# Ending the reading of a two-layer convolution with chunks of the left half instead of pieces of the upper half

## The chip, the cores and the metric

One Trainium2 chip, all 8 cores, each with its own two channels and without communication. The metric is device time in microseconds of the slowest core. Below, PE is TensorE, DVE VectorE, ACT ScalarE, POOL GpSimd and SP SyncE, which here issues every DMA.

## The reference

x is (1, 16, 2048, 2048), float32. Two layers of the same kind follow each other:

```
x = x + conv_L0(group_norm(x))      # 8 groups of two channels
x = x + conv_L1(group_norm(x))
```

`group_norm` takes mean and variance over the whole of both channels of a group, the part above the diagonal too. `conv` is depthwise, 6 x 11 taps; its input and its output are masked to the lower triangle (row >= column). So the upper triangle of x counts in layer 0's statistics and otherwise passes to the output unchanged, while only the lower triangle is convolved. A core holds one group.

## The kernel before, in words

**Layout.** The lower triangle of a channel is cut into 16 chunks `q` of 128 columns. A chunk is 8 tiles of `256 - 16q` words (and 2 words of padding each) on 128 partitions, so chunk 0 is the largest (1032 KB) and chunk 15 the smallest (72 KB). The upper triangle is stored as 8 dense pieces of 1023.5 KB per channel, 16 in all ("upper pieces" 0 to 15 below). Chunks 5 to 15 of both channels are the early ones (22 chunks, `EARLY`), chunks 0 to 4 the late or left ones (10 chunks, `LATE`).

**Reading.** `first_order()` writes down the order in which SP issues the 32 chunks and 16 pieces. The early chunks come at the pace at which PE can use them and the rest fills in between: late chunks first, and pieces alternate with them once more than `UPS_AFTER_LOWS` are left; the list ends with pieces 8 to 15, one chunk behind the first of them. A piece goes into one of four buffers `big`; piece n waits (L497's issue) until piece n-4 is counted. `FIRST` is that order, 34.9 MB.

**What is done to what was read.** A chunk is shifted by ACT (L634), its diagonal strip masked by POOL (L555, and an edge copied for early chunks), then counted by DVE in `bn_stats` slices of up to 512 words (L762). Pieces need no shift: DVE counts twelve of them directly, ACT sums pieces 5, 7, 9 and 11 (L621). `COUNT_ORDER` is DVE's order: by planned landing, a chunk 8 us later than a piece; DVE works strictly in that order. `ACT_FIRST` is ACT's: shifts, sums, and the copies "out" of the early convolutions from PSUM to SBUF (L613).

**PE meanwhile** convolves the early chunks raw in float32 (L1013), 19 of the 22; a chunk with q <= 7 takes four of the eight PSUM banks, so the chunk two later waits for its "out".

**The statistics.** When all but pieces 14 and 15 are counted (after piece 13), DVE aggregates the chunks (L771), the pieces (L772) and combines them with ACT's sums (L775 to L787, thirteen small instructions). Then it counts pieces 14 and 15, aggregates those (L792), adds them (L793 to L796), and PE adds over partitions with a matmul on ones (L1146). This matmul stands in PE's order ahead of the last three early chunks, which cover the scalar chain and the weight and input splitting (L902 is the split's second half) that follow on DVE and ACT.

**Layer 0, late chunks, and the forms.** PE then convolves the late chunks in split float16, channel 0 then channel 1 (12 steps). DVE ends a step with L922, which PE waits for two steps on. Between these, DVE makes the "forms" of the 22 early chunks: scale the raw convolution (L927) and add a copy of x shifted by five columns (L933), which SP loads again from HBM as `xs` (L513). The forms of `xs` share the space of buffers 2 and 3 as a ring: the first ten loads wait for all counting (`NBN`), form 10 waits for form 4 to be mixed, form 12 for 8, forms 14 and 15 for 12, form 16 for 14, forms 17 and 18 for 15.

**The upper half's output** is 16 copies HBM to HBM (`store_upper`, L517). SP issues four ahead of form 10's load, one ahead of each of form 11, 13, 15 and 17's (eight so far, `UPPER_B`), and the last eight behind the output of layer-1 steps 1 to 8.

**Layer 1** convolves all 32 chunks, writes each through one of three stages (L709 and L983, then POOL, then SP at L529); a stage is filled again once its output has landed.

Of the kernel before, what the change touches and what calls it, by code (L numbers as in the profile page):

```python
# [12 lines left out]
AX = mybir.AxisListType  # L13
# [6 lines left out]
EPS = 1e-5  # L20
P = 128
# [11 lines left out]
N_GROUP = CPG * H * W  # L33
# [46 lines left out]
LOW = "low"  # L80
UP = "up"


def first_order():
    late, ups = list(LATE), list(range(NUP))
    rest = []
    while late:
        rest.append((LOW, late.pop(0)))
        if len(ups) > UPS_AFTER_LOWS:
            rest.append((UP, ups.pop(0)))  # L90
    rest += [(UP, n) for n in ups]
# [23 lines left out]
    for item in rest + last:  # L115
# [8 lines left out]
assert FIRST[-UP_LAST:] == [(UP, n) for n in range(NUP - UP_LAST, NUP)]  # L124
# [13 lines left out]
def pieces_of(words):  # L140
# [10 lines left out]
NUP1 = NUP - UP_LAST - len(UPS_SUMMED)
UP1_PIECES = NUP1 * UP_PER
UP2_PIECES = UP_LAST * UP_PER
NBN = LOW_PIECES + UP1_PIECES + UP2_PIECES
# [113 lines left out]
def conv_kernel(nc, xl, xu, xs, w_bands, cst, cst16, out_l, out_u):  # L268
    nc.disable_value_cache = True
    ctx = ExitStack()  # L270
    with ctx:
# [39 lines left out]
        AG_LOW, AG_UP1, AG_UP2 = col(2), col(2), col(2)  # L311
        DEV1, DEV2, MSQ0, MSQ1, MSQ2 = col(), col(), col(), col(), col()
# [19 lines left out]
        def chunk(ch, q):  # L332
            return store[ch][:, CHUNK_AT[q]:CHUNK_AT[q + 1]]
# [147 lines left out]
        def _(sp):  # L481
# [45 lines left out]
            for s, (ch, q) in enumerate(STEPS1):  # L527
# [188 lines left out]
        def _(dve):  # L716
# [28 lines left out]
            n_low = n_up = 0  # L745
            lows_seen = ups_seen = 0
            for what, which in COUNT_ORDER:
                if what == LOW:
                    n = LOW_NO[which]
                    dve.wait_ge(s_masked, n + 1)  # L750
                    src, base, at = chunk(*which), 0, n_low
                    lows_seen += 1
                    if lows_seen == 10:
                        mask_convs()
                elif which in UPS_SUMMED:
                    continue
                else:
                    dve.wait_ge(s_up[which % NBIG], 16 * (which // NBIG + 1))
                    src, at = big[which % NBIG], LOW_PIECES + n_up
                    ups_seen += 1  # L760
                for a, width in pieces_of(words_of((what, which))):
                    V.bn_stats(bn[:, 6 * at:6 * at + 6], src[:, a:a + width]).then_inc(s_bn, 1)  # L762
                    at += 1
                if what == LOW:
                    n_low = at
                else:
                    n_up = at - LOW_PIECES
                if lows_seen == len(LOWS) and ups_seen == NUP1:
                    lows_seen = -1
                    dve.wait_ge(s_bn, BN_UPTO[what, which])  # L770
                    V.bn_aggr(AG_LOW, bn[:, 0:6 * LOW_PIECES])  # L771
                    link(V.bn_aggr(AG_UP1, bn[:, 6 * LOW_PIECES:6 * (LOW_PIECES + UP1_PIECES)]))  # L772
                    low_n, up1_n = LOW_COUNT / N_GROUP, NUP1 * UP_WORDS / N_GROUP
                    dve.wait_ge(s_up_sum, 2 * len(UPS_SUMMED))
                    V.tensor_reduce(SUM_UP, acc_up[:], AX.X, ALU.add)  # L775
                    V.tensor_tensor(DEV1, AG_UP1[:, 0:1], NEG_SHIFT, ALU.add)
                    V.scalar_tensor_tensor(MSQ0, AG_LOW[:, 0:1], AG_LOW[:, 0:1], AG_LOW[:, 1:2], ALU.mult, ALU.add)
                    V.tensor_scalar(SUMS[:, 0:1], AG_LOW[:, 0:1], low_n, None, ALU.mult)
                    link(V.memset(VDUM, 0.0))
                    V.scalar_tensor_tensor(MSQ1, DEV1, DEV1, AG_UP1[:, 1:2], ALU.mult, ALU.add)  # L780
                    V.tensor_scalar(SUMS[:, 1:2], MSQ0, low_n, None, ALU.mult)
                    V.scalar_tensor_tensor(SUMS[:, 2:3], DEV1, up1_n, SUMS[:, 0:1], ALU.mult, ALU.add)
                    link(V.memset(VDUM, 0.0))
                    V.scalar_tensor_tensor(SUMS[:, 2:3], SUM_UP[:, 0:1], 1.0 / N_GROUP, SUMS[:, 2:3], ALU.mult, ALU.add)
                    link(V.scalar_tensor_tensor(SUMS[:, 3:4], MSQ1, up1_n, SUMS[:, 1:2], ALU.mult, ALU.add))
                    link(V.scalar_tensor_tensor(SUMS[:, 3:4], SUM_UP[:, 1:2], 1.0 / N_GROUP, SUMS[:, 3:4], ALU.mult, ALU.add))
                    link(V.tensor_scalar(SUMS[:, 3:4], SUMS[:, 3:4], EPS / P, None, ALU.add))  # L787
# [505 lines left out]
```

## Time and profile before

| | |
|---|---|
| median of 3 runs | 423.99 us (423.16 to 424.33) |
| the profiled execution's own time | 425.2 us |
| its span, slowest core (core 0) | 423.4 us |
| spans of the eight cores | 420.3 to 423.4 us |
| PE / DVE / ACT / POOL busy | 398.7 / 225.4 / 196.3 / 55.6 us |
| moved by DMA | 80.15 MB, mean 189 GB/s |

The span runs from the first to the last instruction of a core; 1.8 us of the execution lie around it. PE is busy for 94% of it, so the time outside PE's work is some 25 us, and each wait of PE has a name in the view of waits. The 40 slices of the page show the DMA engines full (tenths of 9) through the first 11 slices, to about 116 us, which is the reading.

### The profile page before, as it was taken

The numbers are of one execution on the slowest core, as the hardware profiler recorded it, in microseconds if no ns is written. First come the engines' busy times: TensorE is split into PE (matmuls) and PEld (weight loads), VectorE is DVE, ScalarE is ACT, GpSimd is POOL, SyncE is SP. The second block draws the span as 40 slices with busy tenths as digits, with TensorE's granted clock in tenths as the row PEclk, the third lists the DMA queues.
The fourth block names the chain that finished last, engine by engine and source line by source line (L and its number), as shares of the span: only waits on it lengthen the run. The fifth ranks groups of instructions, "written<-read, shape, count | busy, mean of one in ns | idle before, by whom it ended". The sixth has DMA issues, their size and how long they took to land.

```text
span 423.4 us, 6047 instructions; the slowest of 8 cores (420.3 to 423.4 us)
## 1 busy us (share of the span) xinstructions
PE 398.7 (94%) x2332; PEld 256.4 (61%) x2332; DVE 225.4 (53%) x460; ACT 196.3 (46%) x240; POOL 55.6 (13%) x178
## 2 busy tenths in 40 slices
PE   4999999999929999999977989999999999999996
PEld 1895758776615645565544645565556677865665
DVE  2085895828796989898467444754322311111110
ACT  2342946878505577987566534453222311111123
POOL 1220411201000064112320001000100000000001
PEclk9787999999977999999998999999999999999999
DMA  8999999999919997279872000998899983222232
GB/s 205 301 325 321 322 315 330 329 324 327 309 50 252 156 173 150 52 156 212 187 185 94 0 2 0 292 186 181 183 207 207 209 264 135 94 106 119 91 117 99
DMA packets 15804, 80.15 MB, mean 189 GB/s; under 512 B 1952, under 2 KB 4384, under 8 KB 15008
## 3 DMA queue, kind: packets, MB, share of 16 engines
q1 hardware_dynamic: 15776, 79.77, 69.5%
q8 instruction: 18, 0.29, 0.3%
q14 instruction: 10, 0.08, 0.1%
HBM read 61.94 MB, written 34.59 MB: 228 GB/s over the span
## 4 chain that ended last, share of the span: by engine, by line
PE 73%; DMA 10%; DVE 9%; ACT 3%; issue 3%; SPq 0%; POOL 0%; POOLq 0%; ACTq 0%; DVEq 0%
PE psum L1013 68%; DMA big<-xs 6%; DVE bn L762 3%; DMA big<-xu 3%; PE psum L1164 2%; PE psum L1075 2%; DMA store<-xl 2%; PE psum L1134 1%; DVE big L902 1%; ACT junk L621 1%; DVE store L922 1%; DVE store L902 1%; ACT store L665 0%; ACT big L665 0%; ACT store L634 0%
## 5 line engine op out<-in xcount | busy, mean ns | idle before, releaser
L1013 PE MATMUL psum<-store,wparts 128*128 128x384 f16 (+36 forms) x1512 | 217.3, 304 | 4.7 <-DVE store L922 2.4
L1013 PEld LDWEIGHTS psum<-store,wparts 128*128 128x128 f16 x1512 | 136.7, 97 | 82.6 <-issue 7.0
L1013 PE MATMUL psum<-store,bands 128*128 128x384 f32 (+23 forms) x384 | 118.8, 459 | 5.0 <-POOL store L555 5.0
L1013 PEld LDWEIGHTS psum<-store,bands 128*128 128x128 f32 x384 | 72.5, 202 | 38.4 <-issue 14.0
L762 DVE BATCH_NORM_STATS2 bn<-store 128x6 f32<-128x512 f32 (+4 forms) x88 | 43.7, 564 | 18.3 <-POOL store L555 18.1
L709 ACT ACTIVATE big<-psum,sc 128x512 f32<-128x512 f32 (+13 forms) x21 | 17.4, 828 | 76.7 <-PE psum L1013 75.9
L983 DVE TENSOR_SCALAR big<-psum,sc 128x896 f32<-128x896 f32 (+11 forms) x16 | 15.4, 960 | 61.4 <-PE psum L1013 61.4
L634 ACT ACTIVATE store<-store,sc 128x128 f32<-128x128 f32 (+15 forms) x32 | 36.8, 1193 | 10.9 <-DMA store<-xl 10.9
L762 DVE BATCH_NORM_STATS2 bn<-big 128x6 f32<-128x512 f32 (+1 forms) x48 | 29.5, 680 | 22.6 <-DMA big<-xu 22.5
L613 ACT ACTIVATE store<-psum 128x128 f32<-128x128 f32 (+10 forms) x22 | 17.5, 802 | 40.7 <-PE psum L1013 33.5
L1013 PE MATMUL psum<-big,wparts 128*128 128x504 f16 (+5 forms) x162 | 33.3, 351 | 1.3 <-DVE store L902 1.3
L709 ACT ACTIVATE edges<-psum,sc 128x384 f32<-128x384 f32 (+9 forms) x11 | 9.4, 855 | 43.6 <-PE psum L1013 37.9
L988 DVE SCALAR_TENSOR_TENSOR store<-store,sc 128x1408 f16<-128x1408 f32 (+10 forms) x22 | 21.4, 1015 | 10.4 <-POOL store L599 6.9
L933 DVE SCALAR_TENSOR_TENSOR store<-store,big 128x128 f32<-128x128 f32 (+10 forms) x22 | 20.8, 963 | 9.9 <-DMA big<-xs 8.1
L655 ACT ACTIVATE junk<-store,sc 128x128 bf16<-128x128 f32 (+10 forms) x22 | 20.5, 932 | 11.2 <-DVE store L933 9.7
L983 DVE TENSOR_SCALAR edges<-psum,sc 128x1024 f32<-128x1024 f32 (+7 forms) x8 | 8.1, 1010 | 32.6 <-PE psum L1013 29.3
L1013 PEld LDWEIGHTS psum<-big,wparts 128*128 128x128 f16 x162 | 15.6, 97 | 15.8 <-DVE store L902 1.6
L555 POOL TENSOR_TENSOR store<-store,cst 128x128 f32<-128x128 f32 x32 | 13.5, 423 | 78.5 <-ACT store L634 78.4
L922 DVE SCALAR_TENSOR_TENSOR store<-psum,sc,store 128x1920 f16<-128x1920 f32 (+3 forms) x8 | 16.1, 2016 | 8.5 <-ACT junk L655 8.5
L713 ACT ACTIVATE store<-store,sc 128x1408 f16<-128x1408 f32 (+10 forms) x22 | 19.2, 923 | 0.0
L655 ACT ACTIVATE junk<-psum,sc 128x256 bf16<-128x256 f32 (+5 forms) x12 | 18.4, 1530 | 0.0
L685 ACT ACTIVATE store<-psum,sc 128x1920 f16<-128x1920 f32 (+3 forms) x8 | 13.5, 1690 | 8.9 <-DVE psum L916 8.9
(189 smaller groups left out, 271.9 us busy)
## 6 DMA issues: line engine op xcount, KB each, us to landing
big<-xu SPq DMA_DIRECT2D x16, 1023.5 KB, 23.0
out_u<-xu SPq DMA_DIRECT2D x16, 1023.5 KB, 17.4
store<-xl SPq DMA_DIRECT2D x2, 1032.0 KB, 12.4
store<-xl SPq DMA_DIRECT2D x2, 968.0 KB, 25.5
store<-xl SPq DMA_DIRECT2D x2, 904.0 KB, 26.8
out_l<-big SPq DMA_DIRECT2D x2, 896.0 KB, 13.8
store<-xl SPq DMA_DIRECT2D x2, 840.0 KB, 28.8
store<-xl SPq DMA_DIRECT2D x2, 776.0 KB, 29.3
```

Source lines behind the costliest of these rows:

```text
L555: G.tensor_tensor(strip, strip, mask_x, ALU.mult).then_inc(s_masked, 1)
L613: A.activation(raw_of(ch, q), early_ps(k), ACT.Identity).then_inc(s_raw, 1)
L634: A.activation(x, x, ACT.Identity, bias=NEG_SHIFT).then_inc(s_shifted, 1)
L655: return A.activation(o, src, ACT.Square, scale=scale, accum_out=slot(1))
L709: A.activation(tiled(out_stage(s))[:, 0:n], ps1(s)[:, 0:n], ACT.Identity, scale=KS1[ch], bias=OB[ch]).then_inc(s_out_a, 1)
L713: A.activation(parts(*SPLITS[k])[0][:, :, PAD:], raw_of(*SPLITS[k]), ACT.Identity, scale=SZ).then_inc(s_fhi, 1)
L762: V.bn_stats(bn[:, 6 * at:6 * at + 6], src[:, a:a + width]).then_inc(s_bn, 1)
L922: V.scalar_tensor_tensor(lo[:, :, PAD:], ps0(k), ZSM[ch] if q < 0 else ZS[ch], hi[:, :, PAD:], ALU.mult, ALU.subtract).then_inc(s_zlo, 1)
L933: V.scalar_tensor_tensor(raw_of(ch, q), raw_of(ch, q), 1.0, tiled(form_of(k)), ALU.mult, ALU.add, accum_out=form_sums[:, ch, at:at + 1]).t ...
L983: V.tensor_scalar(tiled(out_stage(s))[:, n:], ps1(s)[:, n:], KS1[ch], OB[ch], ALU.mult, ALU.add).then_inc(s_out_v, 1)
L988: V.scalar_tensor_tensor(lo[:, :, PAD:], raw_of(*SPLITS[k]), SZ, hi[:, :, PAD:], ALU.mult, ALU.subtract).then_inc(s_flo, 1)
L1013: ins = T.matmul(out[:, t:t + cnt, o:o + width], wt, src[:, :, p0:p0 + width], start=b not in seen, stop=last_of[b] == n)
```

## The change

The reading's order is new. For the first six late chunks two pieces go ahead of each, for the last four one piece does, so chunks and pieces alternate to the end. The order now ends: piece 13, chunk 2 of channel 1, piece 14, chunk 3, piece 15, chunk 4 of channel 1 (776 KB). The order among the early chunks is as it was. DVE counts all but that last chunk, piece 15 and chunk 3 the last of them, then aggregates and combines, then counts the last chunk and adds it. The "out" copies stand 5 us later in ACT's order (`OUT_LAG_US`). The combining behind the two aggregations is the same thirteen instructions. Six upper copies are issued ahead of form 10's load, none among the later loads, and ten behind layer-1 steps 1 to 10.

```diff
-UP_LAST = 2
-UPS_AFTER_LOWS = 8
+UPS_IN_PAIRS = 6
+OUT_LAG_US = 6.0
     while late:
+        for _ in range(2 if len(late) > len(LATE) - UPS_IN_PAIRS else 1):
+            rest.append((UP, ups.pop(0)))
         rest.append((LOW, late.pop(0)))
-        if len(ups) > UPS_AFTER_LOWS:
-            rest.append((UP, ups.pop(0)))
-    rest += [(UP, n) for n in ups]
-    rest, last = [i for i in rest if i[0] == LOW or i[1] < NUP - UP_LAST], [(UP, n) for n in range(NUP - UP_LAST, NUP)]
...
-COUNT_ORDER = sorted(FIRST[:-UP_LAST], key=lambda i: LOADED_AT[i] + (COUNT_LAG_US if i[0] == LOW else 0)) + FIRST[-UP_LAST:]
+COUNT_ORDER = sorted(FIRST[:-1], key=lambda i: LOADED_AT[i] + (COUNT_LAG_US if i[0] == LOW else 0)) + [LAST]
-                                        + [(EARLY_AT[k] + 1, ("out", k)) for k in range(NE - STATS_BEFORE)], key=lambda e: e[0])]
+                                        + [(EARLY_AT[k] + OUT_LAG_US, ("out", k)) for k in range(NE - STATS_BEFORE)], key=lambda e: e[0])]
-UPPER_FIRST, UPPER_B = 4, 8
+UPPER_B = 6
             for k in range(NE):
-                if XS_AFTER[k] >= 0 and n_upper < UPPER_B:
-                    for _ in range(UPPER_FIRST if n_upper == 0 else k % 2):
-                        store_upper(n_upper)
-                        n_upper += 1
+                if n_upper == 0 and XS_AFTER[k] >= 0:
+                    for n_upper in range(1, UPPER_B + 1):
+                        store_upper(n_upper - 1)
                 load_xs(k)
...
+            dve.wait_ge(s_bn, at_up)
+            V.bn_aggr(AG_LOW, bn[:, 0:6 * at_low])
+            link(V.bn_aggr(AG_UP, bn[:, 6 * at_low:6 * at_up]))
...
+            last_n = LAST_COUNT / N_GROUP
+            dve.wait_ge(s_masked, LOW_NO[LAST[1]] + 1)
+            assert count(*LAST, at_up) == NBN
             dve.wait_ge(s_bn, NBN)
-            link(V.bn_aggr(AG_UP2, bn[:, 6 * (LOW_PIECES + UP1_PIECES):]))
-            link(V.tensor_tensor(DEV2, AG_UP2[:, 0:1], NEG_SHIFT, ALU.add))
-            V.scalar_tensor_tensor(SUMS[:, 2:3], DEV2, up2_n, SUMS[:, 2:3], ALU.mult, ALU.add)
-            link(V.scalar_tensor_tensor(MSQ2, DEV2, DEV2, AG_UP2[:, 1:2], ALU.mult, ALU.add))
-            V.scalar_tensor_tensor(SUMS[:, 3:4], MSQ2, up2_n, SUMS[:, 3:4], ALU.mult, ALU.add).then_inc(s_sums0, 1)
+            link(V.bn_aggr(AG_LAST, bn[:, 6 * at_up:]))
+            V.scalar_tensor_tensor(SUMS[:, 0:1], AG_LAST[:, 0:1], last_n, SUMS[:, 0:1], ALU.mult, ALU.add)
+            link(V.scalar_tensor_tensor(MSQ_LAST, AG_LAST[:, 0:1], AG_LAST[:, 0:1], AG_LAST[:, 1:2], ALU.mult, ALU.add))
+            V.scalar_tensor_tensor(SUMS[:, 2:3], AG_LAST[:, 0:1], last_n, SUMS[:, 2:3], ALU.mult, ALU.add)
+            V.scalar_tensor_tensor(SUMS[:, 1:2], MSQ_LAST, last_n, SUMS[:, 1:2], ALU.mult, ALU.add)
+            V.scalar_tensor_tensor(SUMS[:, 3:4], MSQ_LAST, last_n, SUMS[:, 3:4], ALU.mult, ALU.add).then_inc(s_sums0, 1)
```

## Rows read from the trace of the kernel before

**Rows 1.** Cores: span from first to last instruction, mean granted clock.
```profile
core 0: 423.4 us, clock 0.968
...
core 7: 423.2 us, clock 0.968
```

**Rows 2.** Waits of PE on core 0: total us, times, longest.
```profile
PE psum L1146 <- DVE sc L796: 8.0, 1, 8.0
...
PE psum L1013 <- DVE store L922: 2.4, 1, 2.4
PE psum L1013 <- DVE big L922: 2.3, 1, 2.3
```

**Rows 3.** Waits of PE on core 7, the same columns.
```profile
PE psum L1146 <- DVE sc L796: 10.5, 1, 10.5
...
PE psum L1013 <- DVE store L922: 2.6, 1, 2.6
```

**Rows 4.** Timeline of DVE, end of counting: start us, us, instruction, idle before.
```profile
111.17 4.92 DVE L762 BATCH_NORM_STATS2 bn<-big 128x6 f32<-128x512 f32 x8 [2.99 <-DMA big<-xu]
116.13 2.54 DVE L771 BATCH_NORM_AGGREGATE sc<-bn 128x2 f32<-128x528 f32 x1
118.58 1.18 DVE L772 BATCH_NORM_AGGREGATE sc<-bn 128x2 f32<-128x240 f32 x1
...
121.31 4.84 DVE L762 BATCH_NORM_STATS2 bn<-big 128x6 f32<-128x512 f32 x8
126.18 0.37 DVE L792 BATCH_NORM_AGGREGATE sc<-bn 128x2 f32<-128x48 f32 x1
...
127.11 0.16 DVE L796 SCALAR_TENSOR_TENSOR sc<-sc 128x1 f32<-128x1 f32 x1
```

**Rows 5.** DMA issues at 106.6 and 111.2 us (pieces 14, 15): size, us to landing.
```profile
big<-xu SPq DMA_DIRECT2D x1, 1023.5 KB, 11.2
...
big<-xu SPq DMA_DIRECT2D x1, 1023.5 KB, 8.8
```

**Rows 6.** Stretches on core 0: busy by engine, then granted clock, DMA share, GB/s.
```profile
80.00:90.00 10.00, 10.00 (x44) 7.53 (x43) 6.04 (x11) 6.44 (x6) 1.17 (x3) 1.00 0.99 331
100.00:112.00 12.00, 12.00 (x50) 8.40 (x49) 7.06 (x15) 9.60 (x9) 0.01 (x1) 1.00 0.98 321
```

**Rows 7.** Timeline of DVE on core 1: chunks 3 and 4 of channel 1 counted.
```profile
98.41 3.93 DVE L762 BATCH_NORM_STATS2 bn<-store 128x6 f32<-128x512 f32 x8
```

**Rows 8.** Timeline of DVE: forms 15 and 17 mixed with the reloaded x.
```profile
210.81 1.49 DVE L933 SCALAR_TENSOR_TENSOR store<-store,big 128x1280 f32<-128x1280 f32 x1 [4.33 <-DMA big<-xs]
...
222.93 1.63 DVE L933 SCALAR_TENSOR_TENSOR store<-store,big 128x1408 f32<-128x1408 f32 x1 [3.74 <-DMA big<-xs]
```

**Rows 9.** DMA issues at 196.0, 196.4 and 197.3 us (form 14, copy, form 15).
```profile
big<-xs SPq DMA_DIRECT2D x1, 640.0 KB, 6.3
...
out_u<-xu SPq DMA_DIRECT2D x1, 1023.5 KB, 12.0
...
big<-xs SPq DMA_DIRECT2D x1, 640.0 KB, 13.5
```

**Rows 10.** Timeline of PE: the block behind the first stall on L922.
```profile
215.38 9.05 PE L1013 MATMUL psum<-store,wparts 128*128 128x448 f16 x54 [2.34 <-DVE big L922]
```

**Rows 11.** DMA issues at 131.1 and 133.8 us: first and fourth upper copy.
```profile
out_u<-xu SPq DMA_DIRECT2D x1, 1023.5 KB, 15.5
...
out_u<-xu SPq DMA_DIRECT2D x1, 1023.5 KB, 29.6
```

**Rows 12.** Timeline of DVE: form 10 mixed.
```profile
188.00 1.22 DVE L933 SCALAR_TENSOR_TENSOR store<-store,big 128x1024 f32<-128x1024 f32 x1
```

**Rows 13.** DMA issues at 329.6 us (copy behind layer-1 step 8) and 350.6 us (output of step 11).
```profile
out_u<-xu SPq DMA_DIRECT2D x1, 1023.5 KB, 18.0
...
out_l<-big SPq DMA_DIRECT2D x1, 704.0 KB, 3.1
```

**Rows 14.** Timeline of ACT: layer-1 step 14 out of PSUM, into step 11's stage.
```profile
367.62 0.83 ACT L709 ACTIVATE big<-psum,sc 128x576 f32<-128x576 f32 x1 [4.82 <-PE psum L1013]
```

More of the change, by code:

```diff
@@ L87, in first_order @@
     while late:
+        for _ in range(2 if len(late) > len(LATE) - UPS_IN_PAIRS else 1):
+            rest.append((UP, ups.pop(0)))
         rest.append((LOW, late.pop(0)))
-        if len(ups) > UPS_AFTER_LOWS:
-            rest.append((UP, ups.pop(0)))
-    rest += [(UP, n) for n in ups]
-    rest, last = [i for i in rest if i[0] == LOW or i[1] < NUP - UP_LAST], [(UP, n) for n in range(NUP - UP_LAST, NUP)]
+    assert not ups
     out, t_dma, t_pe = [], 0.0, 0.0
@@ L114, in first_order @@
             done.append(t_pe)
-    for item in rest + last:
+    for item in rest:
         load(item)
@@ L123 @@
 FIRST, LOADED_AT, EARLY_AT = first_order()
-assert FIRST[-UP_LAST:] == [(UP, n) for n in range(NUP - UP_LAST, NUP)]
+LAST = FIRST[-1]
+assert LAST == (LOW, LATE[-1])
 LOWS = [item[1] for item in FIRST if item[0] == LOW]
@@ L145, in words_of @@
     return UP_WORDS if item[0] == UP else TPC * (PAD + nc_of(item[1][1]))
-LOW_PIECES = sum(len(pieces_of(words_of(i))) for i in FIRST if i[0] == LOW)
-LOW_COUNT = sum(words_of(i) for i in FIRST if i[0] == LOW)
+LOW_PIECES = sum(len(pieces_of(words_of(i))) for i in FIRST[:-1] if i[0] == LOW)
+LOW_COUNT = sum(words_of(i) for i in FIRST[:-1] if i[0] == LOW)
+LAST_COUNT = words_of(LAST)
 UP_PER = len(pieces_of(UP_WORDS))
[L151 to L154, printed above, removed]
+NUP_COUNTED = NUP - len(UPS_SUMMED)
+UP_PIECES_ALL = NUP_COUNTED * UP_PER
+NBN = LOW_PIECES + UP_PIECES_ALL + len(pieces_of(LAST_COUNT))
 BN_UPTO = {}
@@ L310, in conv_kernel @@
         SH_BN, SH_AG, NEG_SHIFT = col(6), col(2), col()
-        AG_LOW, AG_UP1, AG_UP2 = col(2), col(2), col(2)
-        DEV1, DEV2, MSQ0, MSQ1, MSQ2 = col(), col(), col(), col(), col()
+        AG_LOW, AG_UP, AG_LAST = col(2), col(2), col(2)
+        DEV_UP, MSQ_LOW, MSQ_UP, MSQ_LAST = col(), col(), col(), col()
         SUM_UP = col(2)
@@ L743, in mask_convs, with count @@
                 V.memset(VDUM, 0.0).then_inc(s_mc, 1)
-            n_low = n_up = 0
-            lows_seen = ups_seen = 0
-            for what, which in COUNT_ORDER:
+            def count(what, which, at):
+                src = chunk(*which) if what == LOW else big[which % NBIG]
+                for a, width in pieces_of(words_of((what, which))):
+                    V.bn_stats(bn[:, 6 * at:6 * at + 6], src[:, a:a + width]).then_inc(s_bn, 1)
+                    at += 1
+                return at
+            at_low, at_up = 0, LOW_PIECES
+            lows_seen = 0
+            for what, which in COUNT_ORDER[:-1]:
                 if what == LOW:
-                    n = LOW_NO[which]
-                    dve.wait_ge(s_masked, n + 1)
-                    src, base, at = chunk(*which), 0, n_low
                     lows_seen += 1
@@ L754, in _ @@
                         mask_convs()
-                elif which in UPS_SUMMED:
-                    continue
-                else:
+                    dve.wait_ge(s_masked, LOW_NO[which] + 1)
+                    at_low = count(what, which, at_low)
+                elif which not in UPS_SUMMED:
                     dve.wait_ge(s_up[which % NBIG], 16 * (which // NBIG + 1))
[L759 to L787, printed above, removed]
@@ L788, in _ @@
-            assert lows_seen == -1 and n_low == LOW_PIECES and n_up == UP1_PIECES + UP2_PIECES
-            up2_n = UP_LAST * UP_WORDS / N_GROUP
-            dve.wait_ge(s_bn, NBN)
-            link(V.bn_aggr(AG_UP2, bn[:, 6 * (LOW_PIECES + UP1_PIECES):]))
-            link(V.tensor_tensor(DEV2, AG_UP2[:, 0:1], NEG_SHIFT, ALU.add))
-            V.scalar_tensor_tensor(SUMS[:, 2:3], DEV2, up2_n, SUMS[:, 2:3], ALU.mult, ALU.add)
-            link(V.scalar_tensor_tensor(MSQ2, DEV2, DEV2, AG_UP2[:, 1:2], ALU.mult, ALU.add))
@@ L796, in _ @@
-            V.scalar_tensor_tensor(SUMS[:, 3:4], MSQ2, up2_n, SUMS[:, 3:4], ALU.mult, ALU.add).then_inc(s_sums0, 1)
+                    at_up = count(what, which, at_up)
+            assert (at_low, at_up) == (LOW_PIECES, LOW_PIECES + UP_PIECES_ALL)
+            dve.wait_ge(s_bn, at_up)
+            V.bn_aggr(AG_LOW, bn[:, 0:6 * at_low])
+            link(V.bn_aggr(AG_UP, bn[:, 6 * at_low:6 * at_up]))
+            low_n, up_n = LOW_COUNT / N_GROUP, NUP_COUNTED * UP_WORDS / N_GROUP
+            dve.wait_ge(s_up_sum, 2 * len(UPS_SUMMED))
@@ new lines, in _ @@
+            V.tensor_reduce(SUM_UP, acc_up[:], AX.X, ALU.add)
+            V.tensor_tensor(DEV_UP, AG_UP[:, 0:1], NEG_SHIFT, ALU.add)
+            V.scalar_tensor_tensor(MSQ_LOW, AG_LOW[:, 0:1], AG_LOW[:, 0:1], AG_LOW[:, 1:2], ALU.mult, ALU.add)
+            V.tensor_scalar(SUMS[:, 0:1], AG_LOW[:, 0:1], low_n, None, ALU.mult)
+            link(V.memset(VDUM, 0.0))
+            V.scalar_tensor_tensor(MSQ_UP, DEV_UP, DEV_UP, AG_UP[:, 1:2], ALU.mult, ALU.add)
+            V.tensor_scalar(SUMS[:, 1:2], MSQ_LOW, low_n, None, ALU.mult)
@@ new lines, in _ @@
+            V.scalar_tensor_tensor(SUMS[:, 2:3], DEV_UP, up_n, SUMS[:, 0:1], ALU.mult, ALU.add)
+            link(V.memset(VDUM, 0.0))
+            V.scalar_tensor_tensor(SUMS[:, 2:3], SUM_UP[:, 0:1], 1.0 / N_GROUP, SUMS[:, 2:3], ALU.mult, ALU.add)
+            link(V.scalar_tensor_tensor(SUMS[:, 3:4], MSQ_UP, up_n, SUMS[:, 1:2], ALU.mult, ALU.add))
+            link(V.scalar_tensor_tensor(SUMS[:, 3:4], SUM_UP[:, 1:2], 1.0 / N_GROUP, SUMS[:, 3:4], ALU.mult, ALU.add))
+            link(V.tensor_scalar(SUMS[:, 3:4], SUMS[:, 3:4], EPS / P, None, ALU.add))
```

## The prediction

> **What bounds the kernel now.** I read the cores first: core 0 has the longest span, 423.4 us, core 7 is 0.2 us behind it [rows 1]. The slowest core makes the time, so an edit must be priced on several cores. Next the waits of PE, because PE is busy for 94% of the span and from 262 us on never waits. On core 0 it waits 8.0 us for the sums of layer 0's statistics, 2.3 and 2.4 us for L922 [rows 2]. On core 7 the first is 10.5 us, and only one of the L922 stalls is there, 2.6 us [rows 3]. The reader is to see that the change aims at two of these waits: the statistics' tail and the L922 stalls. Third, the timeline of DVE between 111 and 128 us shows what stands ahead of the sums; fourth, the DMA issues around 196 us show what stands ahead of L922.
>
> **The tail of the statistics, now.** DVE has waited until piece 12 landed at 111.17 us, counts pieces 12 and 13, aggregates and combines from 116.13 to 121.31, counts pieces 14 and 15 in 4.87 us, and adds them from 126.18 to 127.27 [rows 4]. Piece 14, issued at 106.6, lands at 118.0 and piece 15, issued at 111.2, at 120.0 [rows 5]. So the big aggregation runs while the last two pieces are still on their way, and from 111.17 on DVE, not the DMA, is late (by 1.3 us at 121.3).
>
> **The tail, after.** The same bytes are read, and the DMA engines are 98 to 99% busy at 321 to 331 GB/s now [rows 6], so I let the last item land when it does now, at 120.0. The last is chunk 4 of channel 1, 1552 words x 512 B = 0.795 MB, 2.5 us at 321 GB/s, so piece 15, just ahead of it, lands at 117.5; piece 14 now landed 2.0 us ahead of the last, which gives 118.0. I take 117.7, with 116.5 and 118.2 as ends. What DVE counts ahead of it is piece 14 and chunk 2: piece 14 stands 1.91 MB ahead of piece 15 and lands 5.9 us earlier, near 111.8, and eight slices of 0.6 us [rows 4] end near 116.7, so DVE waits for piece 15. Then, in series on DVE:
> - piece 15: half of 4.84 less overlap, 2.4 us [rows 4];
> - chunk 3 (1680 words), half and a little more of 3.93 for both chunks: 2.0 us [rows 7]. It has been ready since about 117, but stands behind piece 15 in the order;
> - aggregation and combining: 5.2 us from start to start of what follows. The chunks' part covers 504 words in place of 528 (2.54 us), the pieces' part 288 in place of 240 (1.18 us): +0.1 in sum, 5.3 us [rows 4];
> - the last chunk, the rest of 3.93: 1.9 us [rows 7]. It lands at 120.0 and DVE wants it at 127.4, so shift and mask on ACT and POOL, behind nothing else there, have 7 us and are hidden;
> - its aggregation and five small instructions in three linked groups where there were four: 0.9 us for 1.1 [rows 4].
>
> Sum 117.7 + 12.5 = 130.2, against 127.27 now: **3.0 us later** (ends: 1.7 from 116.5, and 3.4 from 118.2). The one chunk in the last step saves 3 us of counting and combining there, but the aggregation of 5.3 us, which started when piece 13 was counted, now starts when everything but 2.5 us of reading is counted. All that follows (PE's matmul on ones, roots, scales, splitting up to L902) hangs on the sums by a chain of its own, so PE shifts by the whole 3.0 us.
>
> At a landing, row and rule differ a little: piece 15 landed only 2.0 us behind piece 14 [rows 5], though its bytes take 3.3 us at 321 GB/s, so a landing trails its bytes by an amount that varies by over 1 us. The Trainium skill ("DMA: Bandwidth & Descriptors", Anatomy of one DMA) gives a DMA about 2.0 us beside its data, most of it the write receipt; by that figure, as an estimate, piece 15 lands at about 117 and the tail comes 2.3 us later instead of 3.0. The sum goes by the rows.
>
> **The rest of the reading.** Two pieces go ahead of each of the first six left chunks, so pieces follow each other at longer distances towards the end: piece 15 needs piece 11's buffer, and between the two stand 7.4 MB, 23 us of reading. No load is late for its buffer. ACT's "out" copies stand later in its order; the tightest is that of early chunk 13, which I find 2 us ahead of the PE block that needs its banks. If it is late PE slips, but PE waits 8.0 us for the sums anyway [rows 2], so up to that nothing is paid: cost 0, and 1 for 1 beyond 8 + 3 us of cover.
>
> **The reloads of x.** SP issues form 14's load at 196.0, an upper copy at 196.4, form 15's load at 197.3. Form 14 lands after 6.3 us, the copy after 12.0, form 15 only after 13.5, at 210.8 [rows 9]. DVE could have taken it at 206.5 and waits 4.33 us; the same happens to form 17 behind the next copy, 3.74 us [rows 8]. Each time L922 is queued behind the waiting instruction on DVE, and PE waits for L922: 2.34 us before 215.38 [rows 10], then 2.4. Without the copies form 15's load follows form 14's: 202.3 + 640 KB at 321 GB/s = 204.3, 2.2 us before 206.5. DVE mixes it to 208.0, L922 ends at about 211.0, PE comes at 213.0. Form 16, issued at 205.5, lands at about 210.7, just in time; form 17 is issued at 208.1 and is there at 213.5, wanted at 215.7. The next L922 ends near 220.3, PE comes at 213.0 + 9.05 = 222.1 [rows 10]. **Both stalls go**: 4.7 us on core 0, 2.6 us on core 7 [rows 2, 3]; over the eight cores the same two lines of the view run from 2.3 to 4.7, mean 3.5. Ends: nothing to 4.7. What is late next is nothing until the second statistics, where the chain stays as it is.
>
> **The first batch** has six copies for four. Four landed at 146.6 to 163.4, 5.6 us each [rows 11], so the sixth lands at 174.6. Form 10's load, issued at 162.8, now queues behind it and lands near 176.6; it is wanted at 188.0 [rows 12]: hidden by 11 us. SP's two more issues cost 1 us where it waits anyway.
>
> **Ten copies at the end for eight.** The last of the eight lands at 347.6; two more, at 5.6 to 6.5 us each, put outputs behind them: the output of step 11, issued at 350.6, lands not after 3.1 us [rows 13] but near 365. Step 14 fills that stage at 367.6 [rows 14]: 2.6 us to spare, and PE's second PSUM half gives 4.8 us more. Cost 0; about 1 us per us beyond 7.
>
> **The sum.** By core: core 0 423.4 + 3.0 - 4.7 = 421.7; core 7 423.2 + 3.0 - 2.6 = 423.6. The mean core gains 0.5 us (3.5 - 3.0). The cores' spread is partly chance, so for the slowest I take a change of -0.2: span 423.2, with the 1.8 us around it 425.0 for the profiled execution's 425.2. On the scale of the medians, 423.99 - 0.2 = **423.8**.
>
> **Rivals.** About 0.3% (1.3 us) is what a measurement of this kernel can tell from no change.
> 1. *Tail nearly free* (faster). The reading ends earlier, as the last four pieces no longer wait for buffers, and piece 15 lands at its early end. For it: the rate fell from 331 to 321 GB/s when the queue got short [rows 6], 0.6 us over 20 us. Against: the engines stayed 98% busy. Tail +1.5, reloads -3.6 on the slowest core: 423.99 - 2.1 = 421.9. Chance 0.27.
> 2. *The copies were not what held the reloads* (slower). If the loads of 640 and 704 KB are late by the ring (form 16 is issued only when 14 is mixed, 17 after 15), or six copies in one batch back up further than 11 us, both L922 stalls stay and the tail's 3.0 us is paid in full: 427.0. It decides from the point where form 15 lands after 208.5 (206.5 and the 2 us by which L922 would be early). Against: form 14, with a copy only behind it, took 6.3 us [rows 9]. Chance 0.13.
> 3. *One stall of the two stays* (slower): form 16 or 17 comes 3 us late. +3.0 - 1.2: 425.8. Chance 0.12.
> 4. *The output stages run out*, ten copies put step 14's output 3 us behind its slack: 426.8. Against: a copy ahead of step 11's output would have to take 12 us. Chance 0.04.
>
> **How the numbers follow.** The forecast has 0.44, and its own range is 422.2 to 425.4 (tail 1.7 to 3.4, reloads 2.3 to 4.7, slowest core by chance). Faster: rival 1 mostly (0.24) and the forecast's low edge (0.06), 0.30. Slower: rivals 2 to 4 (0.27) less what of rival 3 stays within 0.3% (0.03), 0.24. Same: 0.46. Range 421.2 to 426.8: it leaves out the far part of rival 1 and half of rival 2.
>
> **What would show it.** In the profile after: L1146 starts at about 130.4 on core 0, and PE's wait for it is about 11 us; the aggregation starts at about 122 and not 116; no wait of L933 on xs above 1 us and no wait of PE on L922; PE has no new wait behind 340 us. The forecast is wrong if the aggregation starts before 120 (piece 15 early or not waited for), if PE waits for L922 although no copy is between the loads, or if a later wait of PE takes the place of these.

## The result and the profile after

| | before | after |
|---|---|---|
| median | 423.81 us | 421.99 us |
| ratio, with its 95% interval | | 0.9947 (0.9928 to 0.9966) |
| the profiled execution's own time | 425.2 us | 420.9 us |
| longest span | 423.4 us (core 0) | 419.1 us (core 0) |
| PE / DVE / ACT / POOL busy | 398.7 / 225.4 / 196.3 / 55.6 us | 395.5 / 224.9 / 197.0 / 58.5 us |

The change makes the kernel faster by 0.5%, some 2.2 us. Two of the six executions after, 457 and 467 us, in which the cores of one die ran at a lower clock, stand in the median but not in the ratio; the other four have a median of 421.84 us. The time lies inside the range that was given, but "no change that can be told" was forecast as likeliest, and it is not what came. The two profiled executions differ by 4.3 us, twice what the medians do; how that comes about is told under the repeat below.

The waits of PE on core 0 of the kernel after, all that are over 1 us (total us, times, longest):

```profile
PE psum L1144 <- DVE sc L794: 11.7, 1, 11.7
PE psum L1011 <- POOL store L554: 4.8, 1, 4.8
PE psum L1011 <- DVE store L900: 1.5, 1, 1.5
PE psum L1151 <- DVE sc L937: 1.3, 1, 1.3
PE psum L1059 <- DVE junk L724: 1.2, 1, 1.2
```

The wait for the sums, 8.0 us in [rows 2], is 11.7 us, and both waits on L922 (L920 now) are gone. None of the other seven cores has one either. The other four were there before with 5.0, 1.3, 1.3 and 1.2 us.

DVE on core 0 after, the end of the counting (start us, us, instruction, idle before it), which answers to [rows 4]; then the forms 14 to 17, which answer to [rows 8]:

```profile
117.03 2.47 DVE L747 BATCH_NORM_STATS2 bn<-big 128x6 f32<-128x512 f32 x4 [1.58 <-DMA big<-xu]
119.42 2.07 DVE L747 BATCH_NORM_STATS2 bn<-store 128x6 f32<-128x512 f32 x4
121.52 2.43 DVE L767 BATCH_NORM_AGGREGATE sc<-bn 128x2 f32<-128x504 f32 x1
123.87 1.40 DVE L768 BATCH_NORM_AGGREGATE sc<-bn 128x2 f32<-128x288 f32 x1
...
126.80 1.95 DVE L747 BATCH_NORM_STATS2 bn<-store 128x6 f32<-128x512 f32 x4
128.79 0.26 DVE L789 BATCH_NORM_AGGREGATE sc<-bn 128x2 f32<-128x24 f32 x1
...
129.56 0.15 DVE L794 SCALAR_TENSOR_TENSOR sc<-sc 128x1 f32<-128x1 f32 x1
...
206.50 1.48 DVE L931 SCALAR_TENSOR_TENSOR store<-store,big 128x1280 f32<-128x1280 f32 x1
...
208.84 1.48 DVE L931 SCALAR_TENSOR_TENSOR store<-store,big 128x1280 f32<-128x1280 f32 x1
...
210.91 2.34 DVE L920 SCALAR_TENSOR_TENSOR big<-psum,sc,big 128x2048 f16<-128x2048 f32 x1
213.17 1.61 DVE L931 SCALAR_TENSOR_TENSOR store<-store,big 128x1408 f32<-128x1408 f32 x1
...
217.80 1.62 DVE L931 SCALAR_TENSOR_TENSOR store<-store,big 128x1408 f32<-128x1408 f32 x1
```

DVE now waits for piece 15, counts it and chunk 3, aggregates at 121.5 (116.1 before), and ends with one chunk at 129.7, 2.4 us later than before. No form waits for its reload.

**Where the time went.** Three points cut the span of each core: the start of PE's matmul on ones for layer 0's sums, the same for layer 1's, and the end. Between the first two, the waits on L922 stand apart. Means over the eight cores, in us, of every profiled kernel below; the last column is what the cores had read by 100 us:

| | to layer 0's sums | to layer 1's sums, less L922 waits | L922 waits | to the end | MB by 100 us |
|---|---|---|---|---|---|
| before | 128.0 | 118.2 | 3.5 | 172.5 | 30.69 |
| after | 129.2 | 116.8 | 0 | 172.5 | 31.26 |
| copies alone | 128.0 | 116.8 | 0 | 172.5 | 30.70 |
| order alone | 130.9 | 118.1 | 2.1 | 172.5 | 30.72 |
| no copy at form 15 | 128.2 | 117.8 | 2.9 | 172.5 | 30.68 |
| copies, 1 piece last | 129.0 | 116.8 | 0 | 172.5 | 30.69 |
| copies, 4 pieces last | 126.2 | 116.8 | 0 | 172.5 | 30.68 |
| copies, early aggregation | 124.8 | 116.8 | 0 | 172.5 | 30.62 |
| after, "out" lag 1 us | 131.3 | 116.8 | 0 | 172.5 | 30.67 |
| after, once more | 131.4 | 116.8 | 0 | 172.5 | 30.63 |

In the first profile of after the statistics cost only 1.15 us, and the middle gained 4.9 us where 3.5 were forecast. Two questions followed: is the tail really that cheap (rival 1), and where do 1.5 us of the middle come from that are no wait on L922?

### The profile page after: what moved, and what is told of

Read it like the earlier page. It is cut to its first block, busy times and chain, and to the rows that moved or that the text cites. A ratio compares the mean times of both kernels' runs of the same rounds, so it can differ in the third digit from the quotient of the medians.

```text
span 419.1 us, 6047 instructions; the slowest of 8 cores (417.5 to 419.1 us)
## 1 busy us (share of the span) xinstructions
PE 395.5 (94%) x2332; PEld 255.4 (61%) x2332; DVE 224.9 (54%) x461; ACT 197.0 (47%) x240; POOL 58.5 (14%) x178
## 4 chain that ended last, share of the span: by engine, by line
PE 62%; DMA 22%; DVE 8%; ACT 4%; SPq 2%; issue 2%; POOLq 0%; POOL 0%; ACTq 0%; DVEq 0%
PE psum L1011 58%; DMA big<-xu 22%; DVE bn L747 3%; PE psum L1162 2%; ACT junk L620 2%; SPq L488 1%; PE psum L1132 1%; DVE big L900 1%; DVE store L900 1%; ACT store L664 0%; ACT big L664 0%; ACT store L684 0%; ACT junk L654 0%; DVE sc L768 0%; SPq L497 0%
## 5 line engine op out<-in xcount | busy, mean ns | idle before, releaser
L1011 PE MATMUL psum<-store,bands 128*128 128x384 f32 (+23 forms) x384 | 116.5, 452 | 4.8 <-POOL store L554 4.8
L1011 PEld LDWEIGHTS psum<-store,bands 128*128 128x128 f32 x384 | 71.5, 199 | 37.4 <-issue 13.4
L554 POOL TENSOR_TENSOR store<-store,cst 128x128 f32<-128x128 f32 x32 | 13.5, 422 | 99.4 <-ACT store L633 99.4
L920 DVE SCALAR_TENSOR_TENSOR store<-psum,sc,store 128x1920 f16<-128x1920 f32 (+3 forms) x8 | 16.1, 2017 | 8.8 <-ACT junk L654 8.8
L620 ACT ACTIVATE junk<-big,sc 128x2047 bf16<-128x2047 f32 x8 | 16.0, 2004 | 9.3 <-DMA big<-xu 9.2
## 6 DMA issues: line engine op xcount, KB each, us to landing
out_l<-big SPq DMA_DIRECT2D x2, 896.0 KB, 13.5
```

The source lines that it names most:

```text
L620: A.activation(junk[:, 0:UP_WORDS], big[n % NBIG][:, 0:UP_WORDS], func, bias=NEG_SHIFT, accum_out=acc_up[:, k, m:m + 1]).then_inc(s_up_sum, 1)
L920: V.scalar_tensor_tensor(lo[:, :, PAD:], ps0(k), ZSM[ch] if q < 0 else ZS[ch], hi[:, :, PAD:], ALU.mult, ALU.subtract).then_inc(s_zlo, 1)
L1011: ins = T.matmul(out[:, t:t + cnt, o:o + width], wt, src[:, :, p0:p0 + width], start=b not in seen, stop=last_of[b] == n)
```

## Experiments

### Each half of the change by itself

Copies alone is the kernel before with

```diff
-                if XS_AFTER[k] >= 0 and n_upper < UPPER_B:
-                    for _ in range(UPPER_FIRST if n_upper == 0 else k % 2):
-                        store_upper(n_upper)
-                        n_upper += 1
+                if n_upper == 0 and XS_AFTER[k] >= 0:
+                    for n_upper in range(1, UPPER_B + 1):
+                        store_upper(n_upper - 1)
```

and `UPPER_B = 6`. Order alone is the kernel after with the old loop and `UPPER_FIRST, UPPER_B = 4, 8`.

> The kernel before with the change's distribution of upper copies alone (six ahead of form 10's load, none later, ten at the end); reading and statistics as before. Theory: the whole gain is here. From the sums' matmul of layer 0 to that of layer 1 every core takes 116.8 us where it took 121.7 in the mean (the stalls on L922, mean 3.5, and some 1.5 us of slower matmuls after them), while the sums come as before, 128.0 in the mean. Time 423.8 - 4.9 = 418.9 us, ratio about 0.988, so faster than the full change. Rival: the order of reading and the copies need each other (the reloads are relieved because the reading ended earlier); then the stalls stay in part and the ratio is 0.994 to 1.0.

> The changed kernel with the old distribution of upper copies (four, one ahead of forms 11, 13, 15, 17, eight at the end); reading and statistics of the change. Theory: the statistics' tail costs 1 to 3 us (sums at about 129.2 in the mean for 128.0), the stalls on L922 come back with the slower matmuls behind them: ratio 1.003 to 1.005. Second question, why the tail cost 1.2 us and not 3.0: the order itself reads faster (312.6 MB-tenths, that is 31.26 MB by 100 us in the mean of the cores for 30.69 before), theory 'order'; then this kernel shows 31.2 MB again. Rival 'chance': the rate belongs to the execution, and this kernel may show anything between 30.6 and 31.3 and a tail of up to 3 us.

Copies alone: 0.989 (0.9866 to 0.9914). Order alone: 1.0065 (1.0046 to 1.0084). Their product is 0.9954, and the whole change measured 0.9947, and 0.9936 (0.9917 to 0.9955) when run once more at the end: as far as these intervals tell, the halves add. The waits of PE in copies alone, on its slowest core (core 1):

```profile
PE psum L1145 <- DVE sc L795: 10.0, 1, 10.0
PE psum L1012 <- POOL store L554: 5.1, 1, 5.1
PE psum L1152 <- DVE sc L938: 1.3, 1, 1.3
```

and the DMA issues between 195 and 212 us on its core 0 (size, median us to landing):

```profile
big<-xs SPq DMA_DIRECT2D x2, 704.0 KB, 4.9
big<-xs SPq DMA_DIRECT2D x2, 640.0 KB, 4.6
```

Forms 14 to 17 land 3.8 to 5.7 us after issue (the view gives the median of each two), where 13.5 stood in [rows 9] behind a copy, and no wait on L922 is left. Order alone on its slowest core (core 4), waits of PE, then DVE:

```profile
PE psum L1145 <- DVE sc L795: 13.5, 1, 13.5
...
PE psum L1012 <- DVE store L921: 2.5, 1, 2.5
```

```profile
119.97 2.47 DVE L748 BATCH_NORM_STATS2 bn<-big 128x6 f32<-128x512 f32 x4 [0.69 <-DMA big<-xu]
...
124.46 2.43 DVE L768 BATCH_NORM_AGGREGATE sc<-bn 128x2 f32<-128x504 f32 x1
...
131.73 0.26 DVE L790 BATCH_NORM_AGGREGATE sc<-bn 128x2 f32<-128x24 f32 x1
```

The order costs 2.9 us at the sums (130.9 for 128.0) and some 2.8 us of time. The L922 stalls, left in, were shorter in this profile, 2.1 us for 3.5, but that is one execution: over all six the mean core's span is 425.0 us against 422.1 for the kernel before, 2.8 us more, where the profiled one has 423.7. So the price of the statistics was right, and rival 1 falls: the first profile's 1.15 us is not what the order costs.

### The same kernel again, and its "out" lag

```diff
-OUT_LAG_US = 6.0
+OUT_LAG_US = 1.0
```

> The changed kernel with the out copies of the early convolutions at their old place in ACT's order (OUT_LAG_US = 1). Theory (step of the prediction priced at 0): any lateness of ACT in the reading is covered by PE's wait for the sums, so the same time as the changed kernel within 0.2%. Rival: with the lag at 1, ACT waits for PE in front of shifts that are ready, chunks are counted later and SP gets buffers later; sums 1 us or more later, 0.3% slower.

> The changed kernel once more, beside the others on one chip. Theory 'chance' for the rate of reading: it had 31.26 MB by 100 us in its first profile, order_only with the same order 30.72; so this profile may show anything from 30.6 to 31.3, with the sums' matmul between 129 and 131 in the mean accordingly. Rival: with the new distribution of copies the reading of the same order is faster for a reason of its own; then 31.2 or more again. From sums to sums 116.75 us on all cores either way. Ratio 0.994.

Lag 1 gave 0.9933 (0.9915 to 0.9951), the unchanged kernel 0.9936 (0.9917 to 0.9955): the lag neither costs nor brings. DVE in the repeat of after, slowest core (core 7):

```profile
119.35 2.47 DVE L747 BATCH_NORM_STATS2 bn<-big 128x6 f32<-128x512 f32 x4 [1.44 <-DMA big<-xu]
...
123.84 2.43 DVE L767 BATCH_NORM_AGGREGATE sc<-bn 128x2 f32<-128x504 f32 x1
...
131.88 0.15 DVE L794 SCALAR_TENSOR_TENSOR sc<-sc 128x1 f32<-128x1 f32 x1
```

Line by line it is the first profile, 2.3 us later: piece 15 is counted from 119.35 instead of 117.03, and from there to L794 it is 12.5 us in both (each on its slowest core; the means over the cores are 2.3 us apart too). What differs is the reading. The cores of the first profile had read 31.26 MB by 100 us; those of the nine other profiles, whatever their order, 30.62 to 30.72. Two per cent of 100 us is 2 us.

This faster reading is not the chance of one execution. From the sums to the end a core of this kernel takes 289.3 us (116.8 + 172.5), so the mean span of its cores tells when the sums came. It was 418.4 to 419.0 us in each of the four executions that the first ratio rests on, which puts the sums at 129.1 to 129.7, and 420.1 to 420.7 us in each of the five of the repeat, sums at 130.8 to 131.4. The kernel before moved with it: its median was 423.8 us in the first measurement and 425.8 and 425.9 in the two later ones. So all of the first measurement was some 2 us shorter, with either kernel; whether the chip or something else made it so, the record does not show. The profile of before is not of that kind: its 425.2 us lie above all six executions of its measurement (423.16 to 424.69) and among the later ones. That is why the tail's 1.15 us is no price of the order (a profile that read sooner was set against one that did not), and it accounts for the 4.3 us between the two profiled times: 2.0 us between the medians, 1.4 us by which the profile of before stood above its own, and 0.9 us by which that of after stood below 421.84.

### One copy moved

```diff
-                    for _ in range(UPPER_FIRST if n_upper == 0 else k % 2):
+                    for _ in range(UPPER_FIRST if n_upper == 0 else k % 2 * (k != 15)):
```

> The kernel before without the upper copy ahead of form 15's load alone (it moves to the end). Theory: each copy makes the stall of the load behind it: PE's wait for 'big L922' goes, the wait for 'store L922' behind form 17 stays at 1 to 2.6 us; from sums to sums 118 to 120 us. Rival (the reload ring, not the copy, is late): both waits stay. On the clock: if the second stall alone is followed by slower matmuls, the net (sums to sums less stalls) stays near 118.6 on the cores that showed it before; if it was the first or their sum, it falls to 116.8.

The copy did not go to the end, as was meant: the loop still issues eight copies among the loads, so the one left out ahead of form 15's load comes ahead of form 19's (issued at 210.8 us on core 0). One execution: 426.2 us, where the kernel before had a median of 425.8. The stall on L922 behind form 15 is gone, as expected, but the other grew. Waits of PE and DVE's forms 16 and 17 on core 0:

```profile
PE psum L1146 <- DVE sc L796: 9.3, 1, 9.3
...
PE psum L1013 <- DVE store L922: 4.9, 1, 4.9
```

```profile
214.66 1.62 DVE L933 SCALAR_TENSOR_TENSOR store<-store,big 128x1408 f32<-128x1408 f32 x1 [2.47 <-DMA big<-xs]
...
224.26 1.63 DVE L933 SCALAR_TENSOR_TENSOR store<-store,big 128x1408 f32<-128x1408 f32 x1 [5.70 <-DMA big<-xs]
```

and the DMA issues at 207.3 and 209.3 us (the copy, form 17):

```profile
out_u<-xu SPq DMA_DIRECT2D x1, 1023.5 KB, 12.7
...
big<-xs SPq DMA_DIRECT2D x1, 704.0 KB, 14.9
```

The load behind the copy at form 17 takes 14.9 us on core 0, issued 2.0 us behind the copy; before it was issued 6.3 us behind and took 10.6 (7.2 us on core 1, where PE never waits for L922). Over the cores the stalls came to 2.9 us for 3.5: the expectation that the first would go and the second stay at 1 to 2.6 us held for the first only. It did not grow because the load behind the copy got slower: counted from the issue of the copy ahead of it, form 17's load landed after 16.9 us on core 0 in both kernels (206.0 to 222.9 before, 207.3 to 224.2 here). With the first stall gone PE comes for the step sooner, and the load does not: on core 0 the second stall grew by 2.5 us, and the first had been 2.3. So with one copy moved on, most of the waiting moves to the next stall; with none between the loads it is gone (copies alone). The Trainium skill ("DMA: Bandwidth & Descriptors", Queues, rings and completion order) says that an SDMA engine consumes the descriptors of a ring in order; the trace agrees, with 14.9 us behind a copy for form 17's 704 KB and 5.7 us without one (copies alone, core 0).

This run also shows where the rest of the middle lies. By core, wait on L922 and the stretch between the two sums less this wait:

| core | 0 | 1 | 2 | 3 | 4 | 5 | 6 | 7 |
|---|---|---|---|---|---|---|---|---|
| L922 wait, us | 4.9 | 0 | 2.9 | 3.7 | 1.0 | 4.9 | 2.0 | 3.4 |
| stretch less wait, us | 118.3 | 116.8 | 118.6 | 118.6 | 117.0 | 118.3 | 117.0 | 118.4 |

Cores that waited 2.9 us or more lost another 1.5 to 1.9 us somewhere else; the three others lost at most 0.2. Each of these five has one dip of the granted clock after 227 us, before layer 1's sums; the three others have none there. The kernel before shows the same, and where. Windows of its core 0 (busy us and count of PE, PEld, DVE, ACT, POOL; granted clock, DMA share, GB/s):

```profile
223.00:228.00 5.00, 2.59 (x16) 1.44 (x15) 4.96 (x8) 1.78 (x3) 0.00 (x0) 0.93 0.38 125
228.00:233.00 5.00, 5.00 (x26) 2.71 (x25) 2.60 (x6) 4.88 (x7) 0.00 (x0) 0.73 0.13 51
```

of its core 1:

```profile
228.00:233.00 5.00, 5.00 (x34) 3.01 (x33) 2.60 (x5) 4.77 (x7) 0.00 (x0) 1.00 0.00 0
```

and of core 0 after:

```profile
228.00:233.00 5.00, 5.00 (x35) 3.12 (x34) 2.39 (x3) 2.85 (x6) 0.00 (x0) 1.00 0.00 0
```

On core 0 before, PE stood still for 2.4 us in the first window, and in the next it was busy throughout but did 26 matmuls where it does 34 or 35: the granted clock was 0.73, so for part of this window TensorE ran at the lower of its two levels, 1.2 and not 2.4 GHz. Eight of 34 matmuls in 5 us are 1.2 us. On core 1, whose second wait was 1.5 us, the clock stayed at 1.00, and its stretch less waits is 117.1 us against core 0's 118.8. Core 3 is like core 1; the six others have one such dip each and stretches of 118.4 to 118.8 us. On core 5 the dip came behind the first of its two waits, so its price stands in one row of PE's timeline:

```profile
215.91 10.63 PE L1013 MATMUL psum<-store,wparts 128*128 128x448 f16 x54 [2.28 <-DVE big L922]
```

The same 54 matmuls took 9.05 us on core 0, at a granted clock of 1.00 behind a wait of 2.34 us [rows 10]: 1.6 us more. In every kernel without these waits the stretch is 116.8 us.

### How much should stand in the last step

Both are copies alone with one number changed (`UP_LAST`, 2 before), so that one piece, or four, are counted after the aggregation.

> copies_only with UP_LAST = 1: the order of reading stays as before the change, but the big aggregation waits until piece 14 is counted and only piece 15 is counted behind it. Theory: it is the late start of the aggregation and its combining (5.2 us) that made the tail 2.9 us later in order_only, not the order of reading. Piece 14 lands at 118.0, is counted by 120.5, aggregation and combining end at 125.7, piece 15 takes 2.4 and the adding 1.1: sums' matmul at 129.4 to 130.5 in the mean for 128.0 in copies_only, time up by 1.4 to 2.4 us against copies_only. Rival: a short last step is a gain and the chunks in the order were the loss; then it comes at 127.0 or earlier.

> The kernel before with the change's copies and UP_LAST = 4: the order of reading stays, but the big aggregation stands ahead of counting pieces 12 to 15, not only 14 and 15. Theory: DVE idles before piece 12 lands (3 us on core 0), the aggregation of 3.7 us and its combining fit there, and then four pieces at 2.4 us follow from about 113.5, with piece 15 landing at 120: sums at 124.5 to 125.5 for 128.0 in the mean, time 2.5 to 3.5 us below copies_only, about 416 us. Rival: the combining waits for ACT's sum of piece 11 (done at 111.2 to 113.7), the four pieces end 2.4 us after piece 15 has landed at the earliest, and the gain is 1 us or less.

One piece: 0.9913 (0.9887 to 0.994), sums 1.0 us later than in copies alone, at 129.0, a little less than the 129.4 to 130.5 expected. Four: 0.9818 (0.9797 to 0.984), sums 1.9 us earlier. DVE with one piece last, on its slowest core:

```profile
119.17 2.47 DVE L761 BATCH_NORM_STATS2 bn<-big 128x6 f32<-128x512 f32 x4 [1.23 <-DMA big<-xu]
121.68 2.54 DVE L770 BATCH_NORM_AGGREGATE sc<-bn 128x2 f32<-128x528 f32 x1
...
126.96 2.47 DVE L761 BATCH_NORM_STATS2 bn<-big 128x6 f32<-128x512 f32 x4
```

and with four:

```profile
106.93 2.47 DVE L761 BATCH_NORM_STATS2 bn<-big 128x6 f32<-128x512 f32 x4 [4.37 <-DMA big<-xu]
...
111.09 2.54 DVE L770 BATCH_NORM_AGGREGATE sc<-bn 128x2 f32<-128x528 f32 x1
...
116.06 9.59 DVE L761 BATCH_NORM_STATS2 bn<-big 128x6 f32<-128x512 f32 x16
125.68 0.59 DVE L791 BATCH_NORM_AGGREGATE sc<-bn 128x2 f32<-128x96 f32 x1
```

With one, the same series as in the changed kernel: a landing, its counting, 5.3 us of aggregation and combining, a short last step. But it costs 1.0 us and the new order 2.9, so the late start of the aggregation alone is a third of the price. In the mean of the cores the aggregation starts at 116.7 us before, at 120.1 with one piece last, and at 122.6 to 123.1 in the new order (order alone and the repeat), where 2.1 us of counting chunk 3 stand behind the landing as well. With four the 5.3 us run while pieces 12 to 15 are read. It fell short of the 124.5 to 125.5 us expected at the sums, with 126.2: DVE sat idle for 4.4 us before piece 10, and afterwards all 9.6 us of counting stood in a row.

So the idle time was in the wrong place. The last version, copies alone otherwise, fills it: the chunks and the pieces landed so far are aggregated as soon as the last chunk is counted, pieces 10 and 12 to 15 come after, and the combining stands behind piece 13.

```diff
-COUNT_ORDER = sorted(FIRST[:-UP_LAST], key=lambda i: LOADED_AT[i] + (COUNT_LAG_US if i[0] == LOW else 0)) + FIRST[-UP_LAST:]
+LATE_UPS = (10, 12, 13, 14, 15)
+_counted = sorted(FIRST, key=lambda i: LOADED_AT[i] + (COUNT_LAG_US if i[0] == LOW else 0))
+COUNT_ORDER = [i for i in _counted if i[0] == LOW or i[1] not in LATE_UPS] + [(UP, n) for n in LATE_UPS]
...
                     link(V.bn_aggr(AG_UP1, bn[:, 6 * LOW_PIECES:6 * (LOW_PIECES + UP1_PIECES)]))
+                if (what, which) == (UP, 13):
                     low_n, up1_n = LOW_COUNT / N_GROUP, NUP1 * UP_WORDS / N_GROUP
```

> copies_only with the aggregation taken apart: the chunks and seven pieces are aggregated as soon as the last chunk is counted (about 102 to 106 us, where DVE waited for piece 10), then pieces 10, 12 and 13 are counted, the combining with ACT's sums follows, then pieces 14 and 15. Theory: DVE has slack ahead of piece 12 and none behind it, so the 3.7 us of aggregation leave the tail altogether: behind piece 15 (lands at 119 to 120) remain its count of 2.4, an aggregation of 0.7 and 0.7 of adding, sums' matmul at 124.0 to 124.8 in the mean for 126.2 in last4, about 2 us less time. Rival: piece 14's load waits until piece 10 is counted, which is now behind the aggregation; the reading ends later by what that costs and the gain is eaten.

0.9797 (0.9776 to 0.9818), 417.2 us, sums at 124.8 us. Waits of PE and DVE on its slowest core (core 5, 414.9 us):

```profile
PE psum L1148 <- DVE sc L798: 6.9, 1, 6.9
```

```profile
104.42 2.54 DVE L772 BATCH_NORM_AGGREGATE sc<-bn 128x2 f32<-128x528 f32 x1
106.88 0.86 DVE L773 BATCH_NORM_AGGREGATE sc<-bn 128x2 f32<-128x168 f32 x1
107.77 2.47 DVE L763 BATCH_NORM_STATS2 bn<-big 128x6 f32<-128x512 f32 x4
...
119.15 4.86 DVE L763 BATCH_NORM_STATS2 bn<-big 128x6 f32<-128x512 f32 x8 [1.41 <-DMA big<-xu]
124.04 0.70 DVE L794 BATCH_NORM_AGGREGATE sc<-bn 128x2 f32<-128x120 f32 x1
```

The aggregation starts at 104.4, and at 119.15 DVE waits for the last pieces: now the reading is late and not DVE. The rival, a reading that ends later, did not come: piece 15 landed at 120.7 us in the mean of the cores, at 120.5 in copies alone. This version is 2.0% faster than the kernel before and beats the changed one too (0.9797 against 0.9936, both measured beside the same kernel before). Against four pieces last 2 us were expected and some 1 us came (417.2 for 418.6); the intervals overlap, and only the sums (124.8 and 126.2 us) put it ahead.

## Why the prediction was right and wrong

- **The tail, 3.0 us later (1.7 to 3.4): right in size.** Three profiles of this order gave 2.9, 3.3 and 3.4 us against 128.0, the first one, whose reading was ahead, 1.15. The last bytes landed at 120.0 to 120.5 us in the mean of the cores, 120.35 before, as was assumed. On core 0 the aggregation starts at 121.1 to 122.9 us where about 122 was said, and PE's wait is 10.7 to 12.2 us where about 11 was said. A small slip: piece 14, issued at 106.6 and landed after 11.2 us [rows 5], was there at 117.8, not 118.0. The Trainium skill ("DMA: Bandwidth & Descriptors", Anatomy of one DMA) gives the time beside the data as about 2.0 us, fitted for DMAs that GpSimd issues; here SP issues them all. The estimate drawn from it, piece 15 at about 117, does not follow: with the same 2.0 us behind both, the last two landings stand as far apart as their bytes, 2.5 us, so 117.5, and a tail of 2.8. In the traces they stand 1.9 to 2.0 us apart, and piece 15 landed at 116.3 in the first profile and at 118.1 to 118.6 in the three others.
- **Both L922 stalls go: right; their worth was the term that was sized wrong.** It was sized at 3.5 us for the mean core, the length of PE's waits. It measured 4.9 (copies alone, all cores). The missing 1.5 us is the granted clock behind one of the stalls, and it was in the trace of before: the windows from 223 us show 0.93 and 0.73, and the sum had no term for it. A wait was priced by its length alone.
- **The slowest core: wrong too.** Core 7 was given 2.6 us for its one stall and so a small loss (423.6 for 423.2). Its stretch less waits is 118.6 us, 1.8 us above the 116.8 without a stall, so the copies were worth 4.4 us there. The forecast then took -0.2 us for the slowest core, less than the mean core's -0.5. It came the other way round. In the last measurement the mean core's span went from 421.8 to 420.4 us, a gain of 1.4 (the table gives 4.9 less 3.4), and the slowest core's from 424.2 to 421.5, a gain of 2.7. The distance between the two shrank from 2.4 to 1.0 us, and no term of the sum had that. What shrinks it is open: with copies alone it went only from 2.0 to 1.9, with order alone it stayed at 2.0.
- **First batch hidden by 11 us: right.** In copies alone form 10's load landed at 176.7 us on core 0, where 176.6 was worked out. In the changed kernel it landed at 181.5 and was wanted at 190.4, so 9 us were left. On every kernel with six copies in the batch the two sums stand 116.8 us apart.
- **Ten copies at the end cost 0: right, but not by the working.** The waits of ACT on output stages on core 0 after:

```profile
354.77 0.89 ACT L708 ACTIVATE edges<-psum,sc 128x640 f32<-128x640 f32 x1 [8.90 <-DMA out_l<-edges]
360.41 0.88 ACT L708 ACTIVATE big<-psum,sc 128x640 f32<-128x640 f32 x1 [4.75 <-DMA out_l<-big]
364.39 0.83 ACT L708 ACTIVATE big<-psum,sc 128x576 f32<-128x576 f32 x1 [3.10 <-DMA out_l<-big]
```

  Three outputs in a row came late in the changed kernel, not one. Step 11's, issued at 346.0, landed after 17.9 us; 365 less 350.6, or 14.4 us, was worked out. ACT filled that stage at 364.4, 3.2 us earlier than in [rows 14], though the kernel had by then gained 4.3 us: ACT had stood ready 3.1 us before, so the 2.6 us to spare were more than used up. PE did not wait, since the second PSUM half covered it, and the stretch to the end is 172.5 us as before. An eleventh copy there was not tried.
- **"Out" copies 5 us later cost 0: right,** by the lag run.
- **Rival 1** would have ended near the measured time (421.9 for 421.84), but by luck: its mechanism, a tail nearly free, is refuted by three profiles, and the faster reading of the first measurement came to the kernel before as well. **Rivals 2 and 3** (stalls stay) fell with the first profile, and **rival 4** too.

What stays open is when the clock falls. On six cores before it fell behind one wait of 2.3 to 2.6 us, five times the second of the reloads' two or the only one, on core 5 the first; behind first waits of 2.3 to 2.6 us on cores 0, 1 and 3 it did not. So the length of the wait alone doesn't decide it, and no run changed it by itself. That no dip's price is left where the waits are gone is shown by the stretch of 116.8 us in the seven profiles without them; the worth of the copies, 4.9 us, doesn't hang on the cause of the dips.

## What to carry to other kernels

Price a stall of PE by the time between two marks on cores with and without it, not by its length: here the clock behind it cost nearly half as much again (1.5 us on 3.5). Move transfers that nobody waits for out of the queue in front of loads that somebody waits for, all of them and not one to a later load. Before two profiles are subtracted, see whether each lies at the level of its own kernel's other executions. In a statistic read from memory, what must not stand behind the last byte is the long aggregation; a few more items counted after it are cheaper than it is, and its best place is where the counting engine waits for data anyway.

## What was not expected of the hardware

- The same kernel read 31.26 MB per core by 100 us in one profile and 30.62 in another, and its statistics ended 2.3 us apart. The other executions of the two measurements lie as far apart as these profiles do, and so do those of the kernel before, so the rate went with the measurement and not with the single execution.
- 5.7 us for a 704 KB load became 14.9 us behind one 1 MB copy from HBM to HBM, which was issued 2.0 us ahead of it.
- Behind some waits of PE of 2.3 to 2.6 us the granted clock fell (to 0.73 over 5 us on core 0), behind others of the same length it did not; 54 matmuls took 10.63 us for 9.05.
